# A two-layer macaron network on one core: the router steps of the first feed-forward grouped earlier on VectorE, with GpSimd's weighing held at three chunks

### What is the reference?

```python
x = x + 0.5 * _L0_ffn_ref(_layernorm(x), ...)      # the change acts here
x = x + _L0_attn_ref(_layernorm(x), ...)
x = x + 0.5 * _L0_ffn_ref(_layernorm(x), ...)      # the same function again
x = x + 0.5 * _L1_ffn_ref(_layernorm(x), ...)
x = x + _L1_attn_ref(_layernorm(x), ...)
x = x + 0.5 * _L1_ffn_ref(_layernorm(x), ...)

def _L0_ffn_ref(x, ...):                           # E = 16, K = 4, NG = 4, TG = 2
    scores = sigmoid(xf @ gate_w.T)
    sfc = scores + gate_bias
    g_scores = top_k(sfc.reshape(n, NG, 4), 2)[0].sum(-1)
    masked = where(expert in the 2 best groups, sfc, -inf)
    topk_idx = top_k(masked, 4)[1]
    topk_w = scores at topk_idx, divided by their sum, times 2.5
    cw = topk_w spread over the 16 experts
    act = silu(xf @ Wg) * (xf @ Wu)                # all 16 experts, 64 wide each
    y = einsum('nei,ne,ehi->nh', act, cw, Wd)
    return x + y + shared(xf)
```

### Which lines change?

For batch 1, `r1`, `r3` and `r4` move earlier (steps 8, 9, 9 in place of 9, 10, 11), and `W` goes from step 13 to step 11; its `r0` becomes urgent, that is, it runs before `mul` of step 8 in place of behind it. For batches 2 and 3, `r0` to `r4` and `W` each move one step earlier. GpSimd gets a wait in front of three chunks of the first feed-forward: it weighs step 3's chunk once the routing weights of batch 1 are made (`routed` is 2), step 10's once those of batch 2 are, and step 22's once those of batch 3 are. No operation is added or removed otherwise. `NK` is 9.

```diff
-        L0_SECOND = [(6, "T"), (8, "R"), (8, "r0"), (9, "r1"), (9, "r2"), (10, "r3"), (11, "r4"),
-                     (13, "W")]
-        L0_LATER = [(-4, "S"), (-3, "A"), (1, "T"), (3, "R"), (4, "r0"), (5, "r1"), (5, "r2"), (6, "r3"), (6, "r4"),
-                    (8, "W")]
+        L0_SECOND = [(6, "T"), (8, "R"), (8, "r0"), (8, "r1"), (9, "r2"), (9, "r3"), (9, "r4"), (11, "W")]
+        L0_LATER = [(-4, "S"), (-3, "A"), (1, "T"), (3, "R"), (3, "r0"), (4, "r1"), (4, "r2"), (5, "r3"), (5, "r4"),
+                    (7, "W")]
+        QUIET = {3: 2, NK + 1: 3, 2 * NK + 4: 4}
...
                 m = weighed(s, i)
+                if s == 0 and i in QUIET:
+                    pool.wait_ge(routed, QUIET[i])
                 pool.wait_ge(mul_done, NF * s + i + 1)
...
                 for name, st, n in beside(key, i, "dve"):
                     op = (name, st, n)
-                    if urgent is not None and urgent != (name in ("T", "Q", "K")):
+                    first = name in ("T", "Q", "K") or (name, st, n) == ("r0", ST_F0, 1)
+                    if urgent is not None and urgent != first:
                         continue
```

### What does the profiler show before the change?

One profiled execution on the slowest core, in us unless ns is written; L12 is line 12 of the kernel. 1 busy time (PEld: TensorE's weight loads), 2 busy tenths in 40 slices (PEclk: granted clock), 3 DMA queues, 4 the chain that ended last, 5 costly groups with the idle time before them and its releaser, 6 DMA issues.

```text
span 584.9 us, 9680 instructions
## 1 busy us (share of the span) xinstructions
PE 515.4 (88%) x3308; PEld 377.7 (65%) x3308; DVE 416.8 (71%) x1224; ACT 265.6 (45%) x461; POOL 215.3 (37%) x235
## 2 busy tenths in 40 slices
PE   5869797997999999999989988978889998889793
PEld 3658696894556555555548877866746964554693
DVE  4977939529786787989755795979665827984681
ACT  5873142323765666577585343444312306940230
POOL 1270634440231322222243433544741633147163
PEclk9999799999999999999999998989999999979897
DMA  6140547542535225222507133213113120111210
GB/s 210 31 143 4 185 152 174 170 132 82 164 94 165 81 93 164 60 82 83 164 15 313 49 116 110 65 59 101 34 43 84 43 80 21 36 43 57 76 38 24
DMA packets 42208, 56.17 MB, mean 96 GB/s; under 512 B 5842, under 2 KB 22768, under 8 KB 41904
## 3 DMA queue, kind: packets, MB, share of 16 engines
q1 hardware_dynamic: 40112, 51.73, 28.7%
q0 software_dynamic: 2048, 3.83, 2.0%
HBM read 40.77 MB, written 15.07 MB: 95 GB/s over the span
## 4 chain that ended last, share of the span: by engine, by line
PE 49%; DVE 26%; issue 9%; ACT 7%; POOL 4%; DMA 3%; SPq 0%; POOLq 0%; DVEq 0%; ACTq 0%
PE ps L1335 6%; PE ps L1187 6%; PE ps L1304 5%; PE ps L1189 5%; PE ps L1188 5%; PE ps L1320 5%; PE ps L1421 5%; DVE tile_max L923 4%; PE ps L1262 4%; DVE xn L819 3%; PE ps L1458 2%; PE ps L1307 2%; DVE stats L805 2%; POOL disp L566 1%; ACT sil L644 1%
## 5 line engine op out<-in xcount | busy, mean ns | idle before, releaser
L923 DVE TENSOR_REDUCE tile_max<-ps 128x4 f32<-128x512 f32 x160 | 101.9, 684 | 21.5 <-PE ps L1304 13.2
L644 ACT ACTIVATE sil<-ps 128x512 f32<-128x512 f32 x72 | 43.0, 598 | 92.3 <-PE ps L1189 92.1
L1187 PE MATMUL ps<-xh,wuh 128*128 128x512 f32 x144 | 64.2, 446 | 14.8 <-DVE act L910 7.7
L661 ACT ACTIVATE arena_f<-ps 128x512 f32<-128x512 f32 x112 | 61.5, 600 | 25.9 <-PE ps L1320 25.5
L1320 PE MATMUL ps<-arena_r,krow 128*128 128x512 f32 x160 | 69.4, 446 | 0.6 <-DMA arena_r<-mrow 0.4
L1304 PE MATMUL ps<-arena_r,qrow 128*128 128x512 f32 x160 | 66.5, 426 | 3.5 <-DVE tile_max L923 3.4
L1458 PE MATMUL ps<-maskb,identb 128*128 128x512 bf16 x268 | 64.4, 393 | 5.2 <-ACT mgb L622 5.2
L540 POOL TENSOR_TENSOR xs<-veps,mhalf 128x4 f32<-128x4 f32 x24 | 25.9, 1079 | 108.7 <-DVE veps L812 108.6
L1189 PE MATMUL ps<-xl,wuh 128*128 128x512 f32 x144 | 58.9, 409 | 0.0
L1188 PE MATMUL ps<-xh,wul 128*128 128x512 f32 x144 | 58.5, 406 | 0.0
L558 POOL TENSOR_SCALAR_AFFINE_SELECT arena_f<-arena_f 128x512 f32<-128x512 f32 x32 | 20.4, 638 | 87.3 <-ACT arena_f L661 87.3
(11 more groups left out here) (202 smaller groups left out, 1179.6 us busy)
## 6 DMA issues: line engine op xcount, KB each, us to landing
xf<-cw_rows SPq DMA_DIRECT2D x44, 256.0 KB, 3.9
cwb_own<-cw_rows SPq DMA_DIRECT2D x20, 256.0 KB, 3.5
arena_f<-in_w SPq DMA_DIRECT2D x2, 2048.0 KB, 10.2
qrow<-q_rows SPq DMA_DIRECT2D x16, 192.0 KB
arena_r<-k_rows SPq DMA_DIRECT2D x64, 48.0 KB
krow<-k_rows SPq DMA_DIRECT2D x16, 192.0 KB
arena_r<-q_rows SPq DMA_DIRECT2D x64, 48.0 KB
disp<-empty SPq DMA_DIRECT2D x2, 1056.0 KB, 8.5
```

The costliest lines, as they stand in the source:

```text
L644: sc.activation(sil[:, n % 2, :], GU[n % 2][:, 0, :], ACT.Silu).then_inc(silu_done, 1)
L661: sc.activation(pt[k][:, :, P * (t - k):P * (t - k) + P], src, ACT.Exp, scale=DH ** -0.5).then_inc(exp_done, 1)
L923: v.tensor_reduce(tile_max[g % 2][:, t, k, :], src, X, ALU.max).then_inc(max_done, 1)
L1187: pe.matmul(dst, ah, bh, start=start, stop=False)
```

### How fast was the old version?

| | |
|---|---|
| time, median of 3 runs | 585.87 us (585.68 to 589.09) |
| the profiled execution's own time | 586.93 us |
| its span | 584.9 us |
| TensorE matmul busy | 515.4 us (88%) |
| VectorE busy | 416.8 us (71%) |
| ScalarE busy | 265.6 us (45%) |
| GpSimd busy | 215.3 us (37%) |
| the chain of waits that ended last, by engine | PE 49%, DVE 26%, issue 9%, ACT 7%, POOL 4%, DMA 3% |
| first feed-forward in the trace | from the start to about 131 us |

### What happened to the run time?

The edit saved 1.2% of the run time.

The changed kernel takes 582.05 us (median of 17 runs, 576.02 to 586.81) beside 587.84 us for the kernel before in the same comparison (17 runs, 584.06 to 595.83). The ratio is 0.9877, with a 95% interval of 0.9851 to 0.9903: about 1.2% faster. The ratio is that of the means of the fast runs (16 of the changed kernel's 17, 15 of the other's) and stands for some 7.2 us, where the medians of all runs lie 5.8 us apart.

What follows compares the result with a forecast made beforehand. TensorE was taken to pace the first feed-forward, except where making the routing weights gets in its way. The sum was 585.9 - 7 (batches 1 and 2) - 2 (batch 3) = 577 us, between 573 and 582.5.

Steps and rivals of the forecast that it cites:

- GpSimd's weighing slows the small router steps: First feed-forward, batch 1's group scores: a small VectorE step takes 1.14 us while GpSimd weighs, 0.17 us with it quiet.
- the held chunks: Six GpSimd weighings of 1.24 us, delayed by the pause, forecast to end near 48.5 us, about when TensorE wants them.
- The new waits: TensorE waits for the transposes W, now earlier in its list: about 1.9 us each for batches 1 and 2.
- VectorE's other work: First feed-forward: VectorE's work other than the router steps meets the weighing instead, about 1 us.
- The 7 us forecast for batches 1 and 2: Step 10's down-product near 61.5 us instead of 64.67, 1.46 us wait and most slow clock gone: some 7 us by step 18.
- the slow clock: TensorE's granted clock falls to 0.77 over 61 to 71 us, some 2.3 us at full speed; most of it should go.
- step 10's down-product: TensorE product in the first feed-forward, expected near 61.5 us in place of 64.67.
- the 1.46 us wait: One of batch 2's two TensorE waits, 2.68 and 1.46 us, in the kernel before; forecast to be gone.
- the 3.80 us wait: TensorE stands 3.80 us in the kernel before, for the late product behind batch 1's group scores (35.6 to 42.2 us).
- The 2 us forecast for batch 3: Batch 3's marks and weights, about 1.8 us, leave the front of GpSimd's awaited statistics; the 3.00 us wait shrinks about 2 us.
- the later stages: Everything behind the first feed-forward should shift as a whole.

### Why was the prediction right in sign, near in size partly by luck, and wrong on batch 3?

The main cause of the gain: while the routing weights of batches 1 and 2 are made in the first feed-forward, TensorE waits less, and it no longer runs at a slow clock behind its waits. From batch 2's transposes of x to batch 3's the kernel before takes 43.10 us and the changed one 34.11 us; of these 8.99 us, 4.7 are shorter waits and 4.3 the clock (0.88 on the mean before, 1.00 after). Changing batch 1 alone gave 4.76 us; the rest, 4.23 us, is batch 2's.

1. **That GpSimd's weighing slows the small router steps was right, and it is shown.** With the changed order but no pause a step of batch 1's group mask took 1.17 us; with GpSimd held the same instruction took 0.22 us. Without the pause TensorE waited 6.15 us for batch 1's weights in place of 1.52 us, with a granted clock of 0.55 over the next 7 us, and the kernel took as long as before: the ratio was 0.9989 (0.9946 to 1.0031), against 0.9877 with the pause.

2. **That for batch 1 the order has to move with the pause was right.** With the pauses alone and the router in its old places TensorE waited 7.47 us for a held chunk of batch 0 and 4.71 us for one of batch 1, and the kernel was slower, 1.0081 (1.0031 to 1.0131). In the changed order the pause is cheap: TensorE waits 1.52 us for the transposes `W`, GpSimd is held 4.52 us, and no down-product of the held chunks waits for it.

3. **The new waits were about right.** Forecast were 1.9 us at each of the early transposes W of batches 1 and 2; measured were 1.52 and 1.44 us, and the clock stayed full behind both. The weights of batch 1 were forecast for 41 us and were made at 39.8, in a trace that runs 0.8 us early; the held chunks, forecast to end near 48.5 us, ended at 48.8. VectorE's other work did meet the weighing, as forecast at about 1 us (one operation took 2.07 us in place of 0.96), but TensorE did not wait for it.

4. **The 7 us forecast for batches 1 and 2 was too small: it is 9.0 us.** The term that was mis-sized is the slow clock. The forecast can be added up from some 3.2 us up to step 10's down-product, the 1.46 us wait and 2.3 us of clock. The first two, together 4.6 us, are what the shorter waits gave (4.7 us). The clock gave 4.3 us: the forecast priced only the 0.77 over 61 to 71 us, while the trace of the kernel before also has 0.71 over the 5.2 us behind the 3.80 us wait and 0.81 over 71 to 76.9 us. At batch 2 nothing is held by a pause: with the later two pauses taken out the stretch took 34.24 us, so the order alone does it. With batch 2 in the old order its last router steps ran against the weighing again (1.03 us for the last of them, 0.23 in the changed kernel), TensorE waited 2.68 and 1.39 us, and the granted clock was 0.51 over 6 us. With the changed order the waits are 1.44 and 0.72 us at full clock.

5. **The 2 us forecast for batch 3 was wrong.** The step that failed: "Batch 3's marks and weights, about 1.8 us, leave the front of the statistics that GpSimd waits for". They move one step, a product takes their place, and the statistics start as late as ever: with batch 3 put back in its old order they began 18.2 us after batch 3's transposes of x, in the changed order 18.4 us. VectorE has almost no idle time there to be used: 0.66 us in the old order, none in the new (76.6 to 88.4 us in the changed trace). What the early order could have saved is lost to the very effect that the change avoids elsewhere: the first group-score step now meets a weighing and takes 1.24 us in place of 0.19, in all four traces with batch 3's router steps early and in none of the four with them late. Whether the statistics would start earlier without this meeting was not tested. The early W meanwhile makes TensorE wait 2.36 us. In two of the three traces with the early router steps and the early W that was all one wait exchanged for another, and the stage ended within 0.25 us of the old order (54.48 and 54.44 us from the transposes of x to the last addition, before 54.25). In the changed kernel's own trace the clock fell to 0.61 behind the 2.36 us, a layer norm slid in behind three weighings (4.75 us in place of 3.11), and the same stretch took 56.69 us. So batch 3's part gains nothing, and costs some 2.2 us in an execution in which the clock falls; how often it falls is open.

6. **The sum.** In the two profiled executions: 0.8 us of an earlier start that is not the change's, 9.0 us gained by batch 3's transposes, 2.4 us lost after them, and 2.1 us more in everything behind the first feed-forward, together 5.2 us of span. So 2 us too little for batches 1 and 2 stand against 4.4 us too much for batch 3 (a gain of 2 forecast, a loss of 2.4 measured) and 2.1 us for the later stages, which were to shift as a whole. In executions without the fall of the clock the first two errors are about 2 us each and cancel. As a ratio the forecast was 0.985 (577 to 585.9) and the measurement 0.9877, which is near, but in part by luck. The time itself, 582.05 us, is 5 us above the forecast and just inside its range, also because the kernel before took 587.84 us in the comparison and not 585.9.

The part behind the first feed-forward ranged from 453.7 to 459.5 us over eight traces (the kernel before, the changed one and the six variants), with no order that follows the change; the kernel before has one trace among them, at the short end. Whether the later stages give back a little of the gain as a rule stays open. The comparisons of whole times cannot say which of the variants without batch 3's part is best: their ratios, 0.9877 to 0.9904, overlap.

### What carries over to other kernels?

Where a chain of small dependent operations on VectorE shares a stretch with long elementwise work on GpSimd, look whether its links wait out whole GpSimd instructions: here about every second link took 1.1 to 1.3 us in place of 0.2. Hold the long work until the chain is through, and move the chain and its consumers up in the same change. For batch 1 either half alone lost: with the order alone batch 1's first down-product of a weighed chunk came 2.7 us later than in the kernel before, and with the pauses alone TensorE stood 7.47 us for a held chunk. Where something else holds GpSimd until the chain is through, as at batch 2, the order alone is enough. Before moving work earlier in an engine's list, check that the engine has idle time there, and that the work does not fall into a weighing at its new place; in a stretch without a gap the move only exchanges two operations. Waits of the same length can cost differently: read the granted clock behind a wait before pricing it, and behind every wait of the stretch.

### What did the runs show of the hardware that was not expected?

The same 2.36 us wait of TensorE, in the same order of instructions, was followed by a granted clock of 0.61 over 4.4 us in one execution and of 1.00 in two others; 1.5 us waits were followed by a full clock both times in the changed kernel. GpSimd pays as well: beside two-input operations of VectorE two weighings of the changed kernel took 2.92 us, where they take 2.48 us in the kernel before, and VectorE's split of the projection weights took 2.07 us in place of 0.96 us, but neither delayed TensorE.
